# Causal attention and two local-attention layers on one core: another order of the sixteen chunks, and output copies placed by the planner

## The chip, the cores and the metric

The kernel runs on one core of a Trainium2 chip. The metric is the device time of one execution in microseconds (us); lower is better. Engines: TensorE (PE in rows; PEld is its weight load), VectorE (DVE), ScalarE (ACT), GpSimd (POOL), SyncE (SP).

## The reference

```python
x = x + attn(layernorm(x))      # S = 2048 tokens, 128 features, 16 heads of 8, rope, causal softmax
x = x + ffn(layernorm(x))       # two layers of local attention (window 64) and gated MLP
...
scores = jnp.einsum('bqhd,bkhd->bhqk', q, k) * scale
scores = jnp.where(causal, -jnp.inf, scores)
attn = jax.nn.softmax(scores, axis=-1)
out = jnp.einsum('bhqk,bkhd->bqhd', attn, v).reshape(B, S, H * Dh)
return out @ Wo.T
```

## The kernel before

The first part (to 69 us) projects, rotates and stacks queries and keys. The last part (from 472 us) closes the attention and runs the two layers. The change is in the part between, the core of the causal attention.

The core works in 16 chunks (q, g): q is one of four blocks of 512 queries, g one of four groups of four heads. `ORDER` lists the q of each chunk in the order in which they are done. A chunk of block q sees 4(q+1) tiles of 128 keys. Each chunk goes through these steps:

1. Max-score units. For a tile of 128 queries, a pair of heads, a block of up to 512 keys and a parity (which head of the pair), TensorE makes the scores (`max_scores`, L555; L539 adds the mask where the unit lies on the diagonal) and VectorE reduces them to a maximum (`take_max`, L678). After each query tile VectorE reduces the partial maxima (`row_max`, L685). A chunk has 16, 32, 48 or 64 units for q = 0 to 3; there are 640 in all, together as wide as 544 full ones.
2. Turn. When the row maxima of a chunk are complete, GpSimd splits them in two parts (L661 to L667), TensorE transposes them (`turn_max`, L596), ScalarE copies them (`copy_max`, L624), and SyncE sends them with four small DMAs into extra rows of the stacked queries (L701), so that the score matmul subtracts the maximum.
3. Scores. In step s (a tile of 128 keys) TensorE makes four transposed score tiles, one per head (`scores`, L571, with L539 on the diagonal, where tiles are 512, 384, 256, 128 wide), and ScalarE takes the exponential (`exps`, L634). There are 640 of them too.
4. Values. Per step TensorE multiplies the probabilities of the four heads with the values and accumulates into one bank of PSUM (`values`, L586). At the end of a chunk ScalarE copies this bank out (`copy_out`, L640); the values of the next chunk's first step wait for that copy.

Units run ahead of scores: while the scores of chunk k go on, VectorE reduces units of later chunks. Seven banks are shared between the two kinds. The order in which TensorE, ScalarE and VectorE issue all this is laid out when the kernel is built, by `Plan.lay`. It simulates the engines with fixed costs, and at each point it picks a unit, a score tile, a value step or a turn; a turn is possible once the chunk's units are done and `TURN_LAG` has passed, and a chunk's first score `ROWS_LAG` after its turn. Each engine then runs its list in order, with semaphores between them. Before, `copy_out(k - 1)` had a fixed place in ScalarE's list, after the four exponentials of the first step of chunk k, and the planner knew of it only as half a microsecond added there.

Of the kernel before, what the change touches and what calls it, by code (L numbers as in the profile page):

```python
# [45 lines left out]
ORDER = (0, 0, 1, 1, 2, 2, 2, 3, 2, 3, 3, 1, 3, 1, 0, 0)  # L46
# [15 lines left out]
TURN_LAG, ROWS_LAG, FILLED, FREED = 1.2, 3.5, 0.2, 0.15  # L62


class Plan:


    def __init__(self):
        self.units = [(k, t, pair, c, par) for k, (q, g) in enumerate(CHUNKS)
                      for t in range(TPB * q, TPB * (q + 1)) for pair in (2 * g, 2 * g + 1)  # L70
                      for c in range(t // TPB + 1) for par in range(2)]
        self.steps = [(k, kt) for k, (q, g) in enumerate(CHUNKS) for kt in range(TPB * (q + 1))]
        self.steps_through = [sum(TPB * (q + 1) for q, g in CHUNKS[:k + 1]) for k in range(NC)]
        self.units_before = [[[] for j in range(4)] for s in self.steps]
        self.turn_after_unit, self.turn_after_scores = {}, {}
        self.values_after_unit, self.values_after_scores = {}, {}
        self.par, self.score_slot, self.scores_done = ([[] for s in self.steps] for i in range(3))
        self.turn_slot = []
        self.unit_bank, self.slot_bank, self.unit_prior, self.slot_prior = [], [], [], []
        self.lay()  # L80

    def lay(self):
# [5 lines left out]
        item, scored = 0, [0, 0]  # L88
        free = {b: (0.0, None) for b in range(BANKS)}
# [26 lines left out]
        while item < 4 * len(steps):  # L116
# [14 lines left out]
            if len(values_end) < s and (len(values_end) < s - 1 or j >= 1):  # L131
                values_at = max(pe, *rows, slot_end[self.score_slot[len(values_end)][3]] + FREED)
# [5 lines left out]
            if turn_at <= first + 0.1:  # L138
# [8 lines left out]
                slot_end.append(max(pe + 0.2, back(slot_end, 1)) + 0.5)  # L147
# [11 lines left out]
            elif values_now or score_at > first + 0.1:  # L159
# [4 lines left out]
                values_end.append(pe + 0.1)  # L164
                if self.units_before[s][j]:
# [3 lines left out]
            else:  # L169
# [7 lines left out]
                start = max(rows[par] + FILLED, back(slot_end, 1))  # L177
                if s >= DEPTH and j == 0:
                    start = max(start, values_end[s - DEPTH])
                if kt == 0 and j == 3:  # L180
                    start += 0.5 * (k >= 1)
                b = take(self.slot_bank, self.slot_prior)
                slot_end.append(start + 0.075 + 0.43 * (1 - off))
                free[b] = (slot_end[-1], (SLOT, len(slot_end)))
# [29 lines left out]
def first_attention(nc, ctx, a, keep):  # L214
# [317 lines left out]
    with nc.Block() as block:  # L532
# [86 lines left out]
        def _(act):  # L619
# [22 lines left out]
            for s, (k, kt) in enumerate(steps):  # L642
                for j in range(4):
# [3 lines left out]
                    exps(s, j)  # L647
                    if (s, j) in plan.turn_after_scores:
                        copy_max(plan.turn_after_scores[s, j])
                if kt == 0 and k >= 1:  # L650
                    copy_out(k - 1)
# [1132 lines left out]
```

## Time and profile before

| | us |
|---|---|
| median of 3 runs | 881.93 (881.47 to 883.05) |
| the profiled execution | 881.03 |
| its span | 879.2 |
| TensorE busy, share of the span | 798.2, 91% |
| VectorE busy | 657.0, 75% |
| ScalarE busy | 589.0, 67% |
| GpSimd busy | 328.0, 37% |

The span is what the profiler sees of the profiled execution, 1.8 us less than that execution's own time. Busy shares are means over three parts with different limits; a busy TensorE isn't one at its peak.

### The profile page before, as it was taken

What the parts mean: (1) busy time and instruction counts of PE and PEld (TensorE: products, weight loads), DVE (VectorE), ACT (ScalarE), POOL (GpSimd) and SP (SyncE); (2) the same over time, 40 slices, a digit from 0 to 9 for tenths busy, and PEclk for the clock granted to TensorE, in tenths of its full rate; (3) what the DMA queues carried; (4) which work ended last, traced back from release to release, by engine and by line L of the source; (5) the groups of instructions that cost most, each with busy time, mean ns of one, the idle gap of its engine ahead of it and who ended that gap; (6) DMA issues with size and microseconds to landing.
All of it is one profiled execution on the core that took longest, in us unless ns stands there. A gap on an engine that the chain in (4) does not pass through costs nothing. (4 is left out here: it accounts for less than half of the span.)

```text
span 879.2 us, 20142 instructions
## 1 busy us (share of the span) xinstructions
PE 798.2 (91%) x7712; PEld 426.4 (49%) x7712; DVE 657.0 (75%) x1310; ACT 589.0 (67%) x1324; POOL 328.0 (37%) x288
## 2 busy tenths in 40 slices
PE   5768899999989999999999779999999899999987
PEld 2324333234323333334436546666766466666754
DVE  6778889889989999999702676878665668787542
ACT  4662476778848888888995467676763477776631
POOL 4420000000000000000001899999753998898240
PEclk9985979799969999999999999999999999999999
DMA  6000000000000000000003311111230011111101
GB/s 194 1 1 2 2 1 2 1 2 2 1 1 2 1 2 1 2 1 2 3 2 138 127 35 34 38 42 33 48 113 2 13 41 41 39 42 36 30 19 37
DMA packets 26531, 24.96 MB, mean 28 GB/s; under 512 B 12442, under 2 KB 19908, under 8 KB 26180
## 3 DMA queue, kind: packets, MB, share of 16 engines
q1 hardware_dynamic: 26436, 23.67, 9.9%
q8 instruction: 62, 1.02, 0.5%
q14 instruction: 33, 0.27, 0.1%
HBM read 12.13 MB, written 1.05 MB: 15 GB/s over the span
## 5 line engine op out<-in xcount | busy, mean ns | idle before, releaser
L678 DVE TENSOR_REDUCE max_part<-ps 128x1 f32<-128x512 f32 (+3 forms) x640 | 342.8, 602 | 25.5 <-PE ps L555 12.2
L634 ACT ACTIVATE probs<-ps 128x512 f32<-128x512 f32 (+3 forms) x640 | 289.4, 550 | 65.2 <-PE ps L571 37.8
L555 PE MATMUL ps<-k_stack,q_stack 48*128 48x512 bf16 (+3 forms) x640 | 166.3, 375 | 5.8 <-ACT probs L634 2.0
L571 PE MATMUL ps<-q_stack,k_stack 50*128 50x512 bf16 (+3 forms) x640 | 165.0, 366 | 6.4 <-DMA q_stack<-max_rows 4.8
L586 PE MATMUL ps<-probs,v_rows 128*32 128x512 f32 (+3 forms) x1280 | 154.8, 557 | 2.6 <-ACT early L640 1.6
L661 POOL CAST max_high<-max_neg 128x16 bf16<-128x16 f32 x16 | 3.1, 196 | 367.3 <-DVE max_neg L685 367.3
L1486 POOL TENSOR_TENSOR norms<-norms,minus_half 128x16 f32<-128x16 f32 x32 | 93.7, 2929 | 2.7
L555 PEld LDWEIGHTS ps<-k_stack,q_stack 48*128 48x128 bf16 x640 | 48.9, 97 | 92.0 <-DVE max_part L678 42.4
L571 PEld LDWEIGHTS ps<-q_stack,k_stack 50*128 50x128 bf16 x640 | 47.7, 95 | 89.1 <-DVE max_part L678 39.3
L1562 DVE TENSOR_TENSOR early<-ps,xpos_tab 128x512 f32<-128x512 f32 x64 | 41.5, 687 | 54.0 <-PE ps L1133 48.7
L1478 POOL TENSOR_TENSOR early<-early 128x1024 f32<-128x1024 f32 x32 | 75.5, 2361 | 13.7 <-DVE early L1549 13.7
L1376 ACT ACTIVATE probs_l<-ps,nmax 128x128 f32<-128x128 f32 x256 | 71.3, 380 | 12.0 <-DVE nmax L1576 11.7
L1116 PE MATMUL ps<-wqkv,h_t 128*128 128x512 f32 x128 | 67.1, 612 | 3.7 <-DVE early L1612 2.5
L1384 ACT ACTIVATE probs_t<-ps 128x512 f32<-128x512 f32 x64 | 38.8, 606 | 38.7 <-PE ps L1172 38.7
L1492 POOL TENSOR_TENSOR early<-early,norms 128x1024 f32<-128x1024 f32 x32 | 60.9, 1902 | 4.6
L539 PE MATMUL ps<-mask_q,identb 64*128 64x128 bf16 x512 | 59.6, 232 | 0.0
L539 PE MATMUL ps<-mask_k,identb 64*128 64x128 bf16 x512 | 50.7, 219 | 0.0
L1234 PE MATMUL ps<-early,w 128*128 128x512 f32 (+1 forms) x96 | 45.6, 604 | 2.4 <-DVE hidden L1624 2.1
L1133 PE MATMUL ps<-ident,early 128*128 128x128 f32 x256 | 39.3, 276 | 7.9 <-ACT q_t L1359 3.6
L539 PEld LDWEIGHTS ps<-mask_q,identb 64*128 64x128 bf16 x512 | 40.5, 104 | 11.9 <-issue 2.7
L1399 ACT ACTIVATE gate<-ps,b 128x512 f32<-128x512 f32 (+1 forms) x24 | 16.4, 685 | 43.5 <-PE ps L1234 43.5
L1576 DVE TENSOR_REDUCE nmax<-ps 128x8 f32<-128x1024 f32 x32 | 38.9, 1217 | 8.7 <-PE ps L1158 8.7
(123 smaller groups left out, 1312.6 us busy)
## 6 DMA issues: line engine op xcount, KB each, us to landing
v_shifted<-v_l SPq DMA_DIRECT2D x62, 130.0 KB, 2.3
early<-in_rope SPq DMA_DIRECT2D x4, 512.0 KB, 7.6
xpos_tab<-in_xpos SPq DMA_DIRECT2D x2, 1024.0 KB, 6.5
wqkv<-in_wqkv SPq DMA_DIRECT2D x2, 768.0 KB, 7.5
xpos_tab<-in_xpos SPq DMA_DIRECT2D x2, 768.0 KB, 9.6
x_rows<-in_x SPq DMA_DIRECT2D x4, 256.0 KB, 3.8
q_stack<-max_rows SPq DMA_DIRECT2D x64, 2.0 KB
early<-xa SPq DMA_DIRECT2D x32, 32.0 KB
```

The costliest lines, as they stand in the source:

```text
L539: mm = pe.matmul(dst, identb[rows, half, :], mask[rows, half, :], start=False, stop=half == 1)
L555: mm = pe.matmul(dst, qs[own(par), pair, t // TPB, t % TPB * P:(t % TPB + 1) * P], ks[own(par), pair, c, 0:keys], start=True, stop=not diag)
L571: mm = pe.matmul(dst, ks[own_with_max(par), pair, kt // TPB, kt % TPB * P:(kt % TPB + 1) * P], qs[own_with_max(par), pair, q, off:BLK], st ...
L586: mm = pe.matmul(ps[VW * j:VW * (j + 1), OB, off:BLK], v[:, kt, 4 * g + j, :], probs[:, s % DEPTH, j // 2, j % 2, 0:BLK - off], start=kt = ...
L634: act.activation(probs[:, s % DEPTH, j // 2, par, 0:BLK - off], ps[:, plan.slot_bank[plan.score_slot[s][j]], 0:BLK - off], ACT.Exp, scale= ...
L678: dve.tensor_reduce(mpart[:, t % 2, 2 * par + pair % 2, c:c + 1], ps[:, plan.unit_bank[n], 0:width(n)], X_AXIS, ALU.max).then_inc(s_smr, 1)
L1116: mm = pe.matmul(ps[:, QK + i, :], hT[:, at:at + P], w["wqkv"][:, layer, i * INNER:(i + 1) * INNER], start=True, stop=True)
L1234: mm = pe.matmul(ps[0:rows, HID_BANKS[n % 2][i], :], w["w1"][:, layer, at:at + rows], hnT[:, b, :], start=True, stop=True)
L1376: act.activation(sub[:, t % 2, par, n, :], ps[:, SC + par, n * KEYS:(n + 1) * KEYS], ACT.Exp, bias=nmax[:, t % 2, par, n:n + 1]).then_inc( ...
L1478: pool.tensor_tensor(rot[t % 2], turned[t % 2], rot[t % 2], ALU.add).then_inc(s_sum, 1)
L1486: pool.tensor_tensor(norm[:, t % 2, 1, :], norm[:, t % 2, 0, :], half[:, :], ALU.pow).then_inc(s_inv, 1)
L1492: pool.tensor_tensor(both, both, norm[:, t % 2, 1, :].rearrange("p (i h) -> p i h", i=2).unsqueeze(3) .to_broadcast([P, 2, LH, LD]), ALU.m ...
```

## The change

`ORDER` puts the chunks in nearly ascending size: two chunks of the first block, two of the second, a first, a second, a first, two of the third, a second, then the four longest in one row, and two of the third block last. Output copies become work of ScalarE in the planner: `act` is the time at which ScalarE is free, it takes 0.6 for each copy, and the first values of a chunk are planned no earlier than the copy of the chunk before has ended. `place_copies` then puts each copy behind the first exponential that follows the chunk's last values in TensorE's order.

```diff
-ORDER = (0, 0, 1, 1, 2, 2, 2, 3, 2, 3, 3, 1, 3, 1, 0, 0)
+ORDER = (0, 0, 1, 1, 0, 1, 0, 2, 2, 1, 3, 3, 3, 3, 2, 2)
...
+    def place_copies(self):
+
+        at, ended = {}, None
+        for s in range(len(self.steps)):
+            for j in range(4):
+                for n in self.units_before[s][j]:
+                    for done in self.values_after_unit.get(n, ()):
+                        assert ended is None or self.steps[done][1]
+                        ended = self.steps_through.index(done + 1) if done + 1 in self.steps_through else ended
+                if ended is not None:
+                    at[s, j], ended = ended, None
+                for done in self.values_after_scores.get((s, j), ()):
+                    assert ended is None or self.steps[done][1]
+                    ended = self.steps_through.index(done + 1) if done + 1 in self.steps_through else ended
+        return at
...
             if len(values_end) < s and (len(values_end) < s - 1 or j >= 1):
-                values_at = max(pe, *rows, slot_end[self.score_slot[len(values_end)][3]] + FREED)
+                at = len(values_end)
+                values_at = max(pe, *rows, slot_end[self.score_slot[at][3]] + FREED)
+                if steps[at][1] == 0:
+                    values_at = max(values_at, copied + FREED) if copy_from is None else 1e9
...
                 values_end.append(pe + 0.1)
+                if at + 1 in self.steps_through:
+                    copy_from = pe + 0.2
...
-                start = max(rows[par] + FILLED, back(slot_end, 1))
+                start = max(rows[par] + FILLED, act)
                 if s >= DEPTH and j == 0:
                     start = max(start, values_end[s - DEPTH])
-                if kt == 0 and j == 3:
-                    start += 0.5 * (k >= 1)
                 b = take(self.slot_bank, self.slot_prior)
                 slot_end.append(start + 0.075 + 0.43 * (1 - off))
+                act = slot_end[-1]
+                if copy_from is not None:
+                    act = copied = max(act, copy_from) + 0.6
+                    copy_from = None
...
                     exps(s, j)
+                    if (s, j) in plan.copy_after_exps:
+                        copy_out(plan.copy_after_exps[s, j])
                     if (s, j) in plan.turn_after_scores:
                         copy_max(plan.turn_after_scores[s, j])
-                if kt == 0 and k >= 1:
-                    copy_out(k - 1)
             copy_out(NC - 1)
```

The lines of the changed kernel stand 26 further down: L555 becomes L581, L571 L597, L586 L612, L596 L622, L539 L565, L624 L650, L634 L660, L640 L666.

The first place is on TensorE, where the maxima of a fourth-block chunk are turned. Before, this is around the turn (L596) of chunk 7, the first of the fourth block; only max-score units (L555, with their mask, L539) stand between the scores of chunk 6 and those of chunk 7 (L571):

```order
L555 MATMUL ps<-k_stack,q_stack 128x512 x4
L555 MATMUL ps<-k_stack,q_stack 128x128
L539 MATMUL ps<-mask_q,identb 128x128 x2
L596 MATMUL ps<-ident,max_two 8x128 x4
L555 MATMUL ps<-k_stack,q_stack 128x128
L539 MATMUL ps<-mask_q,identb 128x128 x2
L555 MATMUL ps<-k_stack,q_stack 128x512 x4
...
L555 MATMUL ps<-k_stack,q_stack 128x512 x4
L571 MATMUL ps<-q_stack,k_stack 128x512 x3
```

After, the first chunk of the fourth block is chunk 10, and this is TensorE's program from its turn (L622) to its first scores (the last row of L597):

```order
L622 MATMUL ps<-ident,max_two 8x128 x4
L581 MATMUL ps<-k_stack,q_stack 128x512 x2
L597 MATMUL ps<-q_stack,k_stack 128x128
L565 MATMUL ps<-mask_k,identb 128x128 x2
L597 MATMUL ps<-q_stack,k_stack 128x128
...
L581 MATMUL ps<-k_stack,q_stack 128x512 x6
L581 MATMUL ps<-k_stack,q_stack 128x128
L565 MATMUL ps<-mask_q,identb 128x128 x2
L597 MATMUL ps<-q_stack,k_stack 128x512 x3
```

Before, 22 units stand in a row without a score, on both sides of the turn; after, 8, and scores of chunk 9 go on past the turn.

The second place is on TensorE too, between the last values of a chunk and the first of the next. Before, from chunk 4 (first row) to chunk 5 (last row):

```order
L586 MATMUL ps<-probs,v_rows 32x128 x4
L571 MATMUL ps<-q_stack,k_stack 128x512 x2
L555 MATMUL ps<-k_stack,q_stack 128x256
L539 MATMUL ps<-mask_q,identb 128x128 x2
L555 MATMUL ps<-k_stack,q_stack 128x256
L539 MATMUL ps<-mask_q,identb 128x128 x2
L571 MATMUL ps<-q_stack,k_stack 128x512
L586 MATMUL ps<-probs,v_rows 32x512 x4
```

After, from chunk 7 to chunk 8, which are of the same block as those:

```order
L612 MATMUL ps<-probs,v_rows 32x128 x4
L597 MATMUL ps<-q_stack,k_stack 128x512 x2
L581 MATMUL ps<-k_stack,q_stack 128x512
L565 MATMUL ps<-mask_q,identb 128x128 x2
L581 MATMUL ps<-k_stack,q_stack 128x512
L565 MATMUL ps<-mask_q,identb 128x128 x2
L597 MATMUL ps<-q_stack,k_stack 128x512
L581 MATMUL ps<-k_stack,q_stack 128x512
L597 MATMUL ps<-q_stack,k_stack 128x512
L581 MATMUL ps<-k_stack,q_stack 128x512
L612 MATMUL ps<-probs,v_rows 32x512 x4
```

Between the two value steps there are five units and scores before, and eight after. Of ScalarE's copy of the bank: before, it stands behind the four exponentials of chunk 5's first step, whose scores TensorE issued ahead of the first row shown (two of the four of the second step follow that row); after, it stands behind the exponential of the first score tile of these rows.

The third place is the end of ScalarE's program in the core. Before, from the output copy (L640) of chunk 12 on; L634 are exponentials:

```order
L640 ACTIVATE early<-ps 128x512
L634 ACTIVATE probs<-ps 128x512 x16
L634 ACTIVATE probs<-ps 128x384 x4
L634 ACTIVATE probs<-ps 128x256 x4
L634 ACTIVATE probs<-ps 128x128 x4
L634 ACTIVATE probs<-ps 128x512 x4
L640 ACTIVATE early<-ps 128x512
L634 ACTIVATE probs<-ps 128x384 x4
L634 ACTIVATE probs<-ps 128x256 x4
L634 ACTIVATE probs<-ps 128x128 x4
L634 ACTIVATE probs<-ps 128x512 x4
L640 ACTIVATE early<-ps 128x512
```

After, from the copy of the last maxima (L650) to the last output copy (L666):

```order
L650 ACTIVATE max_rows<-ps 8x512
L660 ACTIVATE probs<-ps 128x512 x12
L660 ACTIVATE probs<-ps 128x384 x4
L660 ACTIVATE probs<-ps 128x256 x4
L660 ACTIVATE probs<-ps 128x128 x4
L660 ACTIVATE probs<-ps 128x512 x7
L666 ACTIVATE early<-ps 128x512
L660 ACTIVATE probs<-ps 128x512 x29
L660 ACTIVATE probs<-ps 128x384 x4
L660 ACTIVATE probs<-ps 128x256 x4
L660 ACTIVATE probs<-ps 128x128 x4
L666 ACTIVATE early<-ps 128x512
```

Before, the end holds three short chunks with a copy after each; after, one and a half chunks of the third block, with more tiles of full width.

## Rows read from the trace of the kernel before

**Rows 1.** Windows: start, end, length, busy us of each engine (instructions), clock, DMA.

```profile
core 0: us, PE busy (x) PEld busy (x) DVE busy (x) ACT busy (x) POOL busy (x), PEclk, DMA share, GB/s
69.00:437.00 368.00, 350.03 (x3251) 136.99 (x3250) 343.24 (x704) 271.08 (x584) 9.20 (x45) 0.93 0.01 2
437.00:472.00 35.00, 31.56 (x396) 11.83 (x389) 0.00 (x0) 33.40 (x89) 0.63 (x4) 1.00 0.01 2
```

**Rows 2.** Timeline where the core ends: start, length, instruction, idle before, releaser.

```profile
471.12 0.60 ACT L640 ACTIVATE early<-ps 128x512 f32<-128x512 f32 x1 [0.55 <-PE ps L586]
...
471.99 0.15 POOL L850 MEMSET h_t<- 128x65 f32 x1 [34.22 <-POOLq L532]
```

**Rows 3.** Waits of VectorE, 69 to 437: us in total, times, longest.

```profile
DVE max_part L678 <- PE ps L555: 12.2, 22, 2.2
DVE max_part L678 <- PE ps L539: 11.8, 21, 1.8
```

**Rows 4.** Windows of the core, columns as in group 1.

```profile
124.00:437.00 313.00, 302.06 (x2801) 113.77 (x2805) 295.04 (x590) 246.88 (x529) 6.96 (x34) 0.96 0.01 2
...
150.00:167.00 17.00, 14.51 (x97) 4.77 (x93) 14.54 (x32) 8.27 (x16) 0.61 (x3) 0.70 0.01 1
245.00:263.00 18.00, 14.76 (x91) 5.11 (x88) 15.36 (x33) 8.29 (x17) 0.61 (x3) 0.62 0.00 1
92.00:108.00 16.00, 13.41 (x160) 6.62 (x156) 14.66 (x33) 6.77 (x18) 0.61 (x3) 1.00 0.00 1
124.00:140.00 16.00, 15.54 (x163) 6.68 (x167) 14.55 (x31) 12.59 (x31) 0.21 (x1) 1.00 0.01 3
188.00:196.00 8.00, 7.03 (x54) 1.73 (x46) 5.71 (x13) 5.47 (x11) 0.00 (x0) 0.79 0.01 2
196.00:236.00 40.00, 39.36 (x370) 14.57 (x366) 39.07 (x75) 34.82 (x73) 0.61 (x3) 1.00 0.01 1
296.00:348.00 52.00, 51.09 (x453) 17.54 (x451) 51.43 (x96) 45.75 (x94) 0.61 (x3) 1.00 0.01 2
348.00:420.00 72.00, 70.77 (x705) 27.69 (x701) 68.66 (x140) 60.20 (x132) 1.84 (x9) 1.00 0.01 2
420.00:437.00 17.00, 17.00 (x182) 7.35 (x185) 14.84 (x43) 15.17 (x31) 1.23 (x6) 1.00 0.01 3
```

**Rows 5.** Timeline where chunk 7's maxima are turned, columns as in group 2.

```profile
247.49 1.02 PE L596 MATMUL ps<-ident,max_two 128*8 128x128 f32 x4 [2.35 <-POOL max_two L667]
...
253.25 1.57 ACT L634 ACTIVATE probs<-ps 128x512 f32<-128x512 f32 x3 [4.12 <-PE ps L571]
...
256.83 1.94 PE L586 MATMUL ps<-probs,v_rows 128*32 128x512 f32 x8
...
259.77 1.35 DVE L678 TENSOR_REDUCE max_part<-ps 128x1 f32<-128x256 f32 x3 [1.79 <-PE ps L539]
```

**Rows 6.** ScalarE's waits at copies, TensorE's for them, and chunk 4's copy in time.

```profile
  PE ps L586: 3.5, 5
...
  PE ps L586: 1.6, 3
...
189.82 0.60 ACT L640 ACTIVATE early<-ps 128x512 f32<-128x512 f32 x1 [0.97 <-PE ps L586]
...
190.96 0.29 PE L555 MATMUL ps<-k_stack,q_stack 48*128 48x256 bf16 x2 [0.89 <-ACT probs L634]
...
194.40 0.69 DVE L678 TENSOR_REDUCE max_part<-ps 128x1 f32<-128x512 f32 x1 [2.25 <-PE ps L555]
```

**Rows 7.** Timeline of ScalarE in the tail, columns as in group 2.

```profile
436.55 3.04 ACT L634 ACTIVATE probs<-ps 128x512 f32<-128x512 f32 x6 [0.33 <-PE ps L571]
439.43 0.57 ACT L624 ACTIVATE max_rows<-ps 8x512 bf16<-8x512 f32 x1
...
461.06 5.55 ACT L634 ACTIVATE probs<-ps 128x384 f32<-128x384 f32 x16
466.49 0.61 ACT L640 ACTIVATE early<-ps 128x512 f32<-128x512 f32 x1
```

More of the change, by code:

```diff
@@ L80, in __init__ @@
         self.lay()
+        self.copy_after_exps = self.place_copies()
+    def place_copies(self):
[12 more added lines that the diff above has]
+        return at
     def lay(self):
@@ L88, in lay @@
         item, scored = 0, [0, 0]
+        act, copy_from, copied = 0.0, None, 0.0
         free = {b: (0.0, None) for b in range(BANKS)}
@@ L146, in lay @@
                 b = take(self.slot_bank, self.slot_prior)
-                slot_end.append(max(pe + 0.2, back(slot_end, 1)) + 0.5)
+                slot_end.append(max(pe + 0.2, act) + 0.5)
+                act = slot_end[-1]
                 free[b] = (slot_end[-1], (SLOT, len(slot_end)))
@@ L176, in lay @@
                 self.scores_done[s].append(scored[par])
-                start = max(rows[par] + FILLED, back(slot_end, 1))
+                start = max(rows[par] + FILLED, act)
                 if s >= DEPTH and j == 0:
                     start = max(start, values_end[s - DEPTH])
-                if kt == 0 and j == 3:
-                    start += 0.5 * (k >= 1)
                 b = take(self.slot_bank, self.slot_prior)
                 slot_end.append(start + 0.075 + 0.43 * (1 - off))
+                act = slot_end[-1]
+                if copy_from is not None:
+                    act = copied = max(act, copy_from) + 0.6
+                    copy_from = None
                 free[b] = (slot_end[-1], (SLOT, len(slot_end)))
```

## The prediction

> **What bounds the kernel now.** I read the windows of the whole execution first [rows 1]. The first attention's core runs from 69 to 472 us; what follows, 472 to 879, is untouched by the change. In the core there are two stretches of different nature. From 69 to 437 VectorE has reductions to do and is busy 343.24 of 368.00 us: it idles 24.8 us in all. From 437 to 472 it does nothing, and ScalarE is busy 33.40 of 35.00 us with the last exponentials. So the end of the core is: start + VectorE's work + VectorE's idle time + the tail of exponentials left when the last reduction is done. The work is the same before and after (640 reductions and 64 small ones), so only the idle time and the tail can move. GpSimd, idle for 34 us, starts its first instruction of the next block at 471.99, just after the last output copy (471.12 for 0.60): the next block starts when the core ends [rows 2]. What the core gains, the execution gains.
>
> Then I asked what VectorE waits for from 69 to 437: only for max-score matmuls, 24.0 us in 43 waits [rows 3]. A wait for TensorE is not yet a cause, so I cut the stretch into windows and read VectorE's busy time beside TensorE's granted clock [rows 4]. The loss (length less busy time) is uneven:
> - 124 to 437: 18.0 us of the 24.8, which leaves 6.8 for 69 to 124, the start.
> - 150 to 167: 2.5 us, clock 0.70; 245 to 263: 2.6 us, clock 0.62; 188 to 196: 2.3 us, clock 0.79.
> - 92 to 108 and 124 to 140, small chunks in the scores at full clock: 1.3 and 1.5 us of 16, 9 and 10% of the busy time.
> - 420 to 437, small chunks in the reductions under scores of a long one: 2.2 us, 15% of it, with TensorE busy all 17 us.
> - 196 to 236: 0.9 of 40 (2.4%); 296 to 348: 0.6 of 52 (1.1%); 348 to 420: 3.3 of 72 (4.9%).
>
> The two dips at 150 and 245 have one cause [rows 5]. Chunk 7 is a long one and chunk 6 a shorter: the scores of chunk 6 are exhausted before chunk 7's row maxima are known. TensorE issues only units, waits 2.35 us for GpSimd's split of the maxima, and ScalarE idles 4.12 us until chunk 7's first scores. In this window the granted clock has a mean of 0.62, between the levels of 1.2 and 2.4 GHz. When the scores are back, a set of value matmuls takes 1.94 us and VectorE waits 1.79 us behind it. The dip at 188 is another kind [rows 6]: ScalarE's program stands at the output copy of chunk 4, idles 0.97 us until the last value matmuls of that chunk are done, and so holds back exponentials; TensorE waits 0.89 us for them, the clock's mean over this window is 0.79, and VectorE idles 2.25 us.
>
> **The order of chunks.** Nothing is added or removed: 640 max-score units, 640 score tiles, 160 value steps, 16 turns, 16 copies, 64 small transfers on SyncE's queue, each turn's four still in the order of the chunks. By the order of TensorE's program both kernels are the same up to the 53rd unit and then differ by a few places until the 96 units of the first four chunks, which are the same ones, are out. I take the 6.8 us up to 124 us as they are, and price VectorE's idle time after that. Before it is 313.00 - 295.04 = 18.0 us [rows 4].
>
> After, there are no stretches of 18 and 22 units without a score (before chunks 4 and 7); what remains of the kind is the start, with its 34 and 19 units, and one of 8 units before chunk 10. VectorE's 295 us of work there fall into two parts. The small part is units 105 to 211, done under scores of chunks 2 to 6, which are all of the first two blocks: 107 of 640 units and 88 of 544 full widths, so about 343.24 x 0.165 = 56 us. The loss under small chunks was 9 to 10% of the busy time in two places and 15% in a third; I take 10%, 5.6 us, with 4.9% (2.7 us) and 15% (8.4 us) as bounds. The other part is 295 - 56 = 239 us of reductions of the third and fourth block, nearly all under scores of the same kinds. I take 2.4% (196 to 236), 5.7 us; the bounds are 1.1% and 4.9%, so 2.6 and 11.7 us. The 8 units before chunk 10 take about 5 us of reductions, against 22 units in the dip at 245, which cost 2.6 us: I take half, 1.3, between 0 and 2.6. Sum 12.6 us, so 5.4 us less than now (bounds 5.3 to 22.7, which is 12.7 less to 4.7 more).
>
> **The tail.** From the order of TensorE's program the last unit is followed by 85 scores before and 80 after. Width decides: before 37 are 512 wide and 48 are narrower (16 each of 384, 256, 128), after 56 and 24. On ScalarE [rows 7] a run of six wide ones starts at 436.55 and ends in the next start at 439.43: 0.48 us each. Sixteen with four of each width go from 461.06 to 466.49, 5.43 us, so one of each narrow width costs together (5.43 - 4 x 0.48)/4 = 0.88 us. Check on the trace: at 437 one of the 37 was done, so 36 x 0.48 + 16 x 0.88 = 31.4, three output copies and one copy of maxima at about 0.48 to the next start 1.9, sum 33.3, with 1.2 us of idle time in these rows 34.5; the trace has 471.12 - 437 = 34.1. After, by the same prices and one wide one done: 55 x 0.48 + 8 x 0.88 = 33.4, one output copy and one of maxima 1.0, sum 34.4. The tail is 1.1 us longer, and I keep 0 to 3 for it. The last chunk is now of the third block, but its maxima aren't late: 24 score tiles stand between its turn and its first score, 8 x 0.48 + 5.43 = 9.3 us of exponentials, against 5.8 us from the transpose at 247.49 to the first exponential at 253.25 [rows 5].
>
> **The output copies.** Each costs ScalarE 0.60 us [rows 6], before and after. What moves is the place. Before, ScalarE reached a copy after the first step's four exponentials of the next chunk, which at 8 of the first 12 chunk ends was ahead of the chunk's last values in TensorE's order: it waited, 3.5 us in 5 waits over the core, and TensorE waited for copies 1.6 us in 3 waits [rows 6]. After, the copy stands behind an exponential whose score was issued after the last values, so by the in-order queues ScalarE doesn't wait for it; between a chunk's last values and the next one's first stand 7 to 11 units and scores instead of 3 to 11, as long as reductions run. The direct price is nil to a gain of 1.6 us; ScalarE has 97 us to spare from 69 to 437 [rows 1], which hides the rest. Without that cover 15 copies of 0.6 would cost 9 us. What the edit decides is whether dips like the one at 188 come again. By the places I take none, and have none in the sum. Of before, 1 of 9 chunk starts with scores in front had such a dip; after, 12 are of this kind.
>
> By these rows each window with a clock under 1.00 is one in which TensorE waited or had units alone: it is busy 14.51 of 17 and 14.76 of 18 us there, and 39.36 of 40 in the one at 196 [rows 4]. The Trainium skill ("TensorE: Matmul & The Clock Gate", the section on the HAM clock gate) says the throttled state is the default and activity releases it: the trace agrees, with 0.62 to 0.79 where the engine waits and 1.00 where it is kept busy; by this rule too the two dips go with their starvations. The same page (section "A second HAM failure mode: psum-queue depth-cycling") tells of a kernel whose engine idles briefly between groups while it cycles through PSUM banks, so that the clock swings; this speaks against packing small chunks. By this rule the small part would run like rival 2 below, by the rows at 92 and 124 it stays at 1.00.
>
> **Sum.** -5.4 + 1.1 = -4.3 us. On the profiled execution, 881.03 us (span 879.2 and 1.8 around it), that gives 876.7; it is 0.9 under the median of the runs, 881.93, so I forecast 877.6 us, 0.5% less than that median.
>
> **Rivals.**
> 1. No change: the small part loses 15% (8.4 us), the rest 3.5%, between the 2.4 and 4.9% of the rows (8.4 us), and the dip before chunk 10 its 1.3: 18.1 us, the present loss, paid in small pieces. With the tail 881.9 + 1.1 = 883.0; with the rest at 3.0% 881.8. For it: 420 to 437, where TensorE was busy throughout, and 32 masked score tiles more than before now lie under the reductions rather than in the tail. Against it: 196 to 236, where a chunk end fell too, and the loss was 2.4%.
> 2. Slower: the clock falls at the new chunk ends. Chunks 2 to 6 end every 16 or 32 score tiles, 5.4 to 13.1 us of exponentials by the prices above. Each dip costs 2.3 to 2.6 us [rows 4]. Two would leave nothing (-4.3 + 2 x 2.4 = +0.5, 882.4); from three on it is slower, and with four it is 881.9 - 4.3 + 9.6 = 887. For it: the dip at 188, which needed only 0.89 us of waiting. Against it: the copies no longer stand where ScalarE waits, and 92 to 108 and 124 to 140 held chunk ends at clock 1.00.
> 3. Better than the sum: 4.9% in the small part, 1.1% in the other, no dip: 5.3 us, -12.7 + 1.1 = -11.6, so 870. For it: 296 to 348. Against it: every small stretch of before.
> 4. The change of copies does nothing by itself and a boundary dip comes once, as before: -4.3 + 2.3 = -2.0, 880.
>
> **Numbers.** The sum's case 0.45; rival 3, in whole or half (870 to 875), 0.15; rival 4, 0.12; rival 1, 0.13; rival 2, 0.15. The predicted time is the first one's. From 872 to 884 leaves out the far half of rivals 2 and 3. A measurement of this kernel tells about 0.2%, 1.8 us, from no change. Faster than 880.2: 0.45 + 0.15 and most of rival 4's 0.12, 0.71. Within 0.2%: 0.15. Slower: 0.14.
>
> **What would show it.** VectorE's last reduction ends near 431.6, and its idle time from 69 us on is about 19 us instead of 24.8. The granted clock stays at 1.00 from about 124 us on but for one possible dip when chunk 10's maxima are turned (near 290 us). ScalarE's copies show no wait for value matmuls but the last. The tail, from last reduction to last output copy, is 35 to 36 us instead of 34.1. The stretch after the core keeps its 407 us. The prediction is wrong if the part from 124 to 240 us shows dips at chunk ends, if VectorE's loss there passes 15%, or if the tail grows because ScalarE lags when the last unit is issued.

## The result, and the profile after

| | us |
|---|---|
| before, median of 4 runs | 882.45 (881.47 to 883.05) |
| after, median of 4 runs | 869.76 (868.75 to 870.39) |
| ratio | 0.9863, 95% interval 0.9846 to 0.988 |
| profiled execution of after, its span | 868.75, 867.0 |

The change takes 1.4% off; 877.6 had been forecast, with 872 as the lower end. The page of the kernel after, its span and the busy time of each engine:

```profile
span 867.0 us, 20142 instructions
...
PE 791.0 (91%) x7712; PEld 425.5 (49%) x7712; DVE 656.2 (76%) x1310; ACT 588.8 (68%) x1324; POOL 328.3 (38%) x288
...
L704 DVE TENSOR_REDUCE max_part<-ps 128x1 f32<-128x512 f32 (+3 forms) x640 | 342.2, 602 | 15.4 <-PE ps L581 7.0
```

The work of VectorE is the same, 656 us. What shrank is its idle time before the reductions (the third figure of the group's row), 25.5 us before and 15.4 now.

Windows of the kernel after; columns as in [rows 1]:

```profile
69.00:124.00 55.00, 49.20 (x477) 24.69 (x474) 49.00 (x121) 24.56 (x57) 2.47 (x12) 0.75 0.01 2
69.00:426.00 357.00, 343.97 (x3331) 139.34 (x3326) 342.41 (x703) 269.57 (x592) 9.27 (x45) 0.95 0.01 2
124.00:426.00 302.00, 294.77 (x2857) 114.65 (x2853) 293.40 (x583) 245.02 (x536) 6.80 (x33) 0.99 0.01 2
124.00:180.00 56.00, 54.85 (x626) 25.16 (x624) 53.77 (x119) 41.35 (x100) 1.85 (x9) 1.00 0.01 2
124.00:209.00 85.00, 82.79 (x895) 36.27 (x892) 81.98 (x177) 65.59 (x152) 3.09 (x15) 1.00 0.01 2
209.00:262.00 53.00, 52.55 (x532) 21.24 (x530) 52.10 (x103) 42.69 (x96) 1.01 (x5) 1.00 0.01 2
262.00:278.00 16.00, 14.11 (x109) 4.83 (x109) 13.99 (x29) 9.45 (x21) 0.22 (x1) 0.79 0.01 2
278.00:426.00 148.00, 145.33 (x1327) 52.32 (x1323) 145.33 (x278) 127.29 (x269) 2.47 (x12) 1.00 0.01 2
426.00:461.00 35.00, 31.78 (x316) 9.37 (x312) 0.17 (x1) 34.34 (x81) 0.62 (x3) 1.00 0.01 2
461.00:867.00 406.00, 369.99 (x3792) 256.75 (x3792) 267.92 (x502) 246.06 (x595) 293.15 (x209) 1.00 0.19 49
```

VectorE's stretch now ends at 426 instead of 437 [rows 1]. From 124 us on it loses 302.00 - 293.40 = 8.6 us, where it lost 18.0 [rows 4]. From 124 to 209, the stretch of small chunks, it loses 3.0 of 85 us at a clock of 1.00, 2.2 of them up to 180, where the 211th unit is reduced. One dip is left, 262 to 278, with clock 0.79 and 2.0 us lost. The dips at 150, 188 and 245 of before are gone.

The waits of the kernel after (waiting group, what for: us in total, times, longest), to be set beside [rows 3] and [rows 6]:

```profile
PE ps L612 <- ACT early L666: 1.2, 1, 1.2
...
ACT early L666 <- PE ps L612: 0.5, 1, 0.5
...
DVE max_part L704 <- PE ps L581: 7.0, 16, 0.9
DVE max_part L704 <- PE ps L565: 6.3, 9, 1.9
```

VectorE waits for max-score matmuls 13.3 us in 25 waits instead of 24.0 in 43. ScalarE no longer waits at an output copy, but at the last. TensorE waits for one copy, and that in the tail.

The timeline of the kernel after, VectorE's in the dip and at its end, ScalarE's in the tail, and GpSimd's next block (start, duration, and in brackets the idle time before):

```profile
269.58 0.69 DVE L704 TENSOR_REDUCE max_part<-ps 128x1 f32<-128x512 f32 x1 [0.52 <-PE ps L581]
...
273.67 1.95 DVE L704 TENSOR_REDUCE max_part<-ps 128x1 f32<-128x512 f32 x4 [0.94 <-PE ps L581]
276.10 2.48 DVE L704 TENSOR_REDUCE max_part<-ps 128x1 f32<-128x512 f32 x4 [0.47 <-PE ps L581]
...
426.01 0.17 DVE L711 TENSOR_REDUCE max_neg<-max_part 128x4 f32<-128x12 f32 x1
...
441.68 0.67 ACT L666 ACTIVATE early<-ps 128x512 f32<-128x512 f32 x1
...
460.48 0.60 ACT L666 ACTIVATE early<-ps 128x512 f32<-128x512 f32 x1 [0.54 <-PE ps L612]
461.35 0.15 POOL L876 MEMSET h_t<- 128x65 f32 x1 [34.34 <-POOLq L558]
```

So the tail of exponentials, from the last reduction's end (426.18) to the start of the last copy, is 34.3 us; before it was 471.12 - 436.95 = 34.2 [rows 2], 436.95 being where VectorE's list ended. The spans, 879.2 and 867.0, differ by 12.2 us: 10.7 in VectorE's stretch, 1.6 in what follows the core, nothing in start and tail.

### The profile page after: what moved, and what is told of

Read it like the earlier page. It is cut to its first block and busy times, and to the rows that moved or that the text cites. A ratio compares the mean times of both kernels' runs of the same rounds, so it can differ in the third digit from the quotient of the medians.

```text
span 867.0 us, 20142 instructions
## 1 busy us (share of the span) xinstructions
PE 791.0 (91%) x7712; PEld 425.5 (49%) x7712; DVE 656.2 (76%) x1310; ACT 588.8 (68%) x1324; POOL 328.3 (38%) x288
## 5 line engine op out<-in xcount | busy, mean ns | idle before, releaser
L704 DVE TENSOR_REDUCE max_part<-ps 128x1 f32<-128x512 f32 (+3 forms) x640 | 342.2, 602 | 15.4 <-PE ps L581 7.0
L660 ACT ACTIVATE probs<-ps 128x512 f32<-128x512 f32 (+3 forms) x640 | 290.0, 557 | 68.8 <-PE ps L597 34.9
L581 PE MATMUL ps<-k_stack,q_stack 48*128 48x512 bf16 (+3 forms) x640 | 161.2, 366 | 4.4 <-DVE max_part L704 1.9
L597 PE MATMUL ps<-q_stack,k_stack 50*128 50x512 bf16 (+3 forms) x640 | 157.4, 360 | 5.2 <-DMA q_stack<-max_rows 4.4
L612 PE MATMUL ps<-probs,v_rows 128*32 128x512 f32 (+3 forms) x1280 | 152.6, 549 | 2.4 <-ACT early L666 1.2
L581 PEld LDWEIGHTS ps<-k_stack,q_stack 48*128 48x128 bf16 x640 | 49.1, 96 | 86.9 <-DVE max_part L704 43.2
L597 PEld LDWEIGHTS ps<-q_stack,k_stack 50*128 50x128 bf16 x640 | 45.5, 94 | 85.8 <-ACT probs L660 48.1
L565 PE MATMUL ps<-mask_q,identb 64*128 64x128 bf16 x512 | 58.6, 229 | 0.0
L565 PE MATMUL ps<-mask_k,identb 64*128 64x128 bf16 x512 | 51.7, 219 | 0.0
L565 PEld LDWEIGHTS ps<-mask_q,identb 64*128 64x128 bf16 x512 | 40.8, 102 | 12.7 <-issue 2.6
```

What stands on the lines that cost most here:

```text
L565: mm = pe.matmul(dst, identb[rows, half, :], mask[rows, half, :], start=False, stop=half == 1)
L581: mm = pe.matmul(dst, qs[own(par), pair, t // TPB, t % TPB * P:(t % TPB + 1) * P], ks[own(par), pair, c, 0:keys], start=True, stop=not diag)
L597: mm = pe.matmul(dst, ks[own_with_max(par), pair, kt // TPB, kt % TPB * P:(kt % TPB + 1) * P], qs[own_with_max(par), pair, q, off:BLK], st ...
L612: mm = pe.matmul(ps[VW * j:VW * (j + 1), OB, off:BLK], v[:, kt, 4 * g + j, :], probs[:, s % DEPTH, j // 2, j % 2, 0:BLK - off], start=kt = ...
L660: act.activation(probs[:, s % DEPTH, j // 2, par, 0:BLK - off], ps[:, plan.slot_bank[plan.score_slot[s][j]], 0:BLK - off], ACT.Exp, scale= ...
L704: dve.tensor_reduce(mpart[:, t % 2, 2 * par + pair % 2, c:c + 1], ps[:, plan.unit_bank[n], 0:width(n)], X_AXIS, ALU.max).then_inc(s_smr, 1)
```

## The experiments

All are compared with the kernel before in the same batch. Below, "the account" is the planner's account of output copies: the copy takes 0.6 us of ScalarE, and a chunk's first values are planned after it. "Idle" is VectorE's idle time before its reductions, as in the group's row above. Two theories were at stake. **Order**: the gain comes from where the long chunks stand, and the copies are worth nothing. **Account**: copies that TensorE must wait for are what costs, and the account is what removes them. Later runs add theories C (the account acts by holding back a chunk's first values) and D (it acts by ScalarE's time in the plan).

A "starvation" is a run of units without a score between them: ScalarE has no exponentials to do. A "dip" is a stretch with a granted clock under 1.00.

| run | ratio (95% interval) | median us | idle | TensorE's waits for copies: us, times | tail |
|---|---|---|---|---|---|
| place only | 1.0053 (1.0034 to 1.0073) | 884.77 | 26.7 | 11.0, 9 | 39.1 |
| old order | 1.0052 (1.003 to 1.0074) | 884.48 | 28.5 | 3.8, 3 | 37.5 |
| new order, old costs | 0.9991 (0.9971 to 1.0011) | 879.60 | 22.5 | 7.3, 7 | 37.2 |
| long chunk early | 1.0057 (1.0035 to 1.008) | 885.47 | 17.9 | 3.2, 2 | 46.4 |
| no wait rule | 1.0049 (1.0032 to 1.0066) | 885.06 | 28.0 | 12.8, 13 | 37.0 |
| copy free of time | 0.9982 (0.9966 to 0.9999) | 878.61 | 20.9 | 1.7, 1 | 36.9 |
| short chunks last | 0.9964 (0.9945 to 0.9982) | 876.73 | 19.8 | 2.5, 2 | 35.5 |
| longest last | 0.9901 (0.988 to 0.9922) | 871.19 | 16.6 | 1.0, 1 | 38.2 |
| the change again | 0.9859 (0.9836 to 0.9883) | 869.43 | 16.8 | 1.2, 1 | 34.3 |
| one third-block chunk before | 0.9931 (0.9903 to 0.9958) | 873.77 | 19.1 | 1.7, 1 | 35.2 |
| first block spread | 0.9855 (0.983 to 0.9879) | 868.93 | 14.6 | 1.2, 1 | 36.4 |
| more delay | 0.9935 (0.9914 to 0.9956) | 875.22 | 20.4 | 1.2, 1 | 35.9 |

Before itself has idle 25.5, tail 34.2, and TensorE's waits for copies are 1.6 us in 3; all 3 lie in the tail. In the stretch of reductions no value matmul of before waited for a copy. An edit of the planner also lays out the whole list anew: in front of chunk 10 the change has 8 units without a score, more delay 12, "new order, old costs" and "copy free of time" 16, "no wait rule" 21. So no ratio above is the effect of one wait alone.

### The parts apart

**Place only.** `place_copies` added to the kernel before; order and planner costs as they were.

```diff
                     exps(s, j)
+                    if (s, j) in plan.copy_after_exps:
+                        copy_out(plan.copy_after_exps[s, j])
...
-                if kt == 0 and k >= 1:
-                    copy_out(k - 1)
```

> The order of chunks and the planner's costs of before; only the place of the output copies in ScalarE's list is the new one (behind the first exponential after the chunk's last values). Theory A, the order did it: the copies are hidden anyway, 881 to 883 us, the dip at 188 us stays. Theory B, the copies did it: ScalarE no longer waits at the copies, the dip at 188 (2.25 us of VectorE's idle time) and part of the small waits go, 876 to 880 us.

It was slower by 0.5%, which neither theory had in its range. ScalarE stops waiting for values, but the values now wait for ScalarE. TensorE's waits for output copies in this run, the longest in its timeline, and the window where before had the dip at 188:

```profile
PE ps L603 <- ACT early L657: 11.0, 9, 2.2
```

```profile
447.39 1.15 PE L603 MATMUL ps<-probs,v_rows 128*32 128x512 f32 x8 [2.21 <-ACT early L657]
```

```profile
188.00:196.00 8.00, 7.53 (x60) 2.01 (x60) 7.18 (x15) 6.71 (x14) 0.00 (x0) 1.00 0.01 2
```

The cost is in the tail: three of the nine waits lie there (2.21, 1.97 and 1.97 us), and it is 39.1 us instead of 34.2. The stretch of reductions got shorter, 366.2 us instead of 368.0, and the dip at 188 is gone: clock 1.00, 0.8 us lost instead of 2.3. So in this profile the new place takes a dip out of the reductions and costs more than that at the three chunk ends of the old order's tail.

**Old order.** All of the change but `ORDER`.

```diff
-ORDER = (0, 0, 1, 1, 0, 1, 0, 2, 2, 1, 3, 3, 3, 3, 2, 2)
+ORDER = (0, 0, 1, 1, 2, 2, 2, 3, 2, 3, 3, 1, 3, 1, 0, 0)
```

> Everything of the change but the order of chunks: the planner's new account of the copies and their new place, with the old order. Theory A: still 880 to 883 us, since both long stretches of units without a score (17 and 20 units) are in it. Theory B: 870 to 875 us.

The account does what it should (no wait for a copy is left in the reductions; all 3 lie in the tail), and the kernel is still slower than before by 0.5%, outside the ranges of both theories. In the profile it is 5.0 us slower: 3.3 of them in the tail (37.5 us instead of 34.2, with those 3 waits), 1.6 in the reductions (369.6 us instead of 368.0). In the reductions the cost sits where chunks 4 and 7 are turned, behind 17 and 20 units without a score. Windows of this run, then VectorE's and TensorE's timeline there:

```profile
158.70:173.70 15.00, 14.99 (x86) 4.41 (x85) 11.26 (x23) 10.32 (x20) 0.00 (x0) 0.68 0.00 1
248.70:263.70 15.00, 14.10 (x70) 3.97 (x69) 10.98 (x24) 7.88 (x16) 0.00 (x0) 0.50 0.01 2
```

```profile
255.21 1.93 PE L612 MATMUL ps<-probs,v_rows 128*32 128x512 f32 x8
...
258.14 1.35 DVE L704 TENSOR_REDUCE max_part<-ps 128x1 f32<-128x256 f32 x3 [1.81 <-PE ps L565]
...
260.17 1.93 PE L612 MATMUL ps<-probs,v_rows 128*32 128x512 f32 x8
...
262.67 2.22 DVE L704 TENSOR_REDUCE max_part<-ps 128x1 f32<-128x512 f32 x4 [1.91 <-PE ps L581]
```

Each dip costs 3.7 and 4.0 us (length less VectorE's busy time) instead of the 2.5 and 2.6 of before [rows 4]: at chunk 7 two sets of value matmuls, and not one [rows 5], run at the lower of the two clock levels, 1.93 us a set instead of 1.06, and VectorE waits behind each.

**New order, old costs.** The order and `place_copies`, with the planner's costs of before; the edit is against the changed kernel.

```diff
-                if steps[at][1] == 0:
-                    values_at = max(values_at, copied + FREED) if copy_from is None else 1e9
...
-                    act = copied = max(act, copy_from) + 0.6
...
+                if kt == 0 and j == 3:
+                    start += 0.5 * (k >= 1)
```

> The new order and the new place of the copies, but the planner's costs of before (half a microsecond at a fixed place). Its list has 16 units without a score before chunk 10 and 7 before chunk 8, where the changed kernel has 8 and none. Theory A: most of the gain is there, 871 to 873 us, the difference to 869.8 being the longer starvation. Theory B, the planner's account of the copies is what keeps small chunks cheap: VectorE loses 10% under them and the time is 876 to 879 us.

(The 7 units stand before chunk 7, not 8.) The new order with the new place of the copies gives nothing that can be told from no change; its 879.60 us are just above theory B's range. Its waits for copies, two windows that answer to 124 to 209 and 278 to 426 of after, and one chunk end in the first of them:

```profile
PE ps L603 <- ACT early L657: 7.3, 7, 2.8
```

```profile
123.30:209.70 86.40, 82.71 (x893) 35.19 (x888) 79.83 (x171) 65.07 (x151) 2.47 (x12) 0.98 0.01 2
284.00:432.40 148.40, 143.80 (x1317) 51.65 (x1313) 144.10 (x277) 126.49 (x266) 2.50 (x13) 1.00 0.01 2
```

```profile
164.10 1.93 PE L603 MATMUL ps<-probs,v_rows 128*32 128x512 f32 x8 [1.30 <-ACT early L657]
...
166.61 2.21 DVE L695 TENSOR_REDUCE max_part<-ps 128x1 f32<-128x512 f32 x4 [2.39 <-PE ps L572]
```

VectorE loses 6.6 us (8.2% of its busy time) in the small part, where the change loses 3.0, and 4.3 (3.0%) in the other, where the change loses 2.7. At the chunk end shown TensorE waits 1.30 us for the copy, the set of values behind it runs at the lower clock level, and VectorE waits 2.39 us. The rest of the difference to the change is 1.8 us between these two windows, with the 16 units (4.7 us lost where the change loses 2.9), 1.6 us in the second window, and a tail of 37.2 us instead of 34.3. The new order together with the old fixed place of the copies was not run. `place_copies` changes ScalarE's list alone, so TensorE's list would be the one of this run; but in before, with that place, no values in the reductions waited for a copy. What the order is worth without any change to the copies is therefore open.

**No wait rule.** The change without the rule on first values; the 0.6 of ScalarE's time stays.

```diff
-                if steps[at][1] == 0:
-                    values_at = max(values_at, copied + FREED) if copy_from is None else 1e9
```

> The changed kernel without one rule of its planner: a chunk's first values are no longer held back until the output copy of the chunk before is planned to have ended. ScalarE's time still counts the copy. Between a chunk's last values and the next one's first there are then 3 to 5 units and scores at most chunk ends, where the changed kernel has 7 to 11. Theory C, the gap between those two value steps is what the planner's account buys: TensorE waits for copies about 1 us at each of 10 chunk ends, and the time is 1.0 to 1.4% over the changed kernel (ratio to the kernel before 0.996 to 1.000). Theory D, it is ScalarE's time in the account: the ratio stays at 0.986 to 0.989.

It was 0.5% slower than before, so 1.9% above the change: more than the 1.0 to 1.4% of theory C, and the largest effect of an edit of the planner here. TensorE's waits for copies in this run, in total and in its timeline, and VectorE's timeline in the same stretch:

```profile
PE ps L610 <- ACT early L664: 12.8, 13, 2.2
```

```profile
158.38 1.06 PE L610 MATMUL ps<-probs,v_rows 128*32 128x512 f32 x8 [1.19 <-ACT early L664]
...
186.34 1.06 PE L610 MATMUL ps<-probs,v_rows 128*32 128x512 f32 x8 [0.72 <-ACT early L664]
...
160.34 4.56 DVE L702 TENSOR_REDUCE max_part<-ps 128x1 f32<-128x512 f32 x10 [1.73 <-PE ps L579]
...
188.29 4.56 DVE L702 TENSOR_REDUCE max_part<-ps 128x1 f32<-128x512 f32 x10 [0.91 <-PE ps L579]
```

The pairs are to be read together: TensorE stops 1.19 us at 158.38, then does the values (1.06), and the reduction at 160.34 has waited 1.73 us; 0.72 becomes 0.91. All 12 waits before the tail have such a partner 1.4 to 2.5 us later. The partners sum to 11.4 us; this run's idle time is 12.6 us above the change's (28.0 - 15.4). VectorE has little slack, so what stops TensorE's queue at a chunk end stops the reductions. The match isn't exact: part of the partners' time would have been there anyway, and one of them (1.54 us) lies in the dip behind the 21 units. Its windows, the same two parts and that dip:

```profile
125.80:212.00 86.20, 80.62 (x890) 34.87 (x885) 79.21 (x169) 64.02 (x149) 2.48 (x12) 1.00 0.01 2
300.00:440.70 140.70, 134.61 (x1235) 49.36 (x1227) 133.82 (x256) 116.78 (x247) 2.47 (x12) 1.00 0.01 2
275.00:289.00 14.00, 12.92 (x79) 3.78 (x79) 10.30 (x21) 8.98 (x18) 0.00 (x0) 0.62 0.01 1
```

Small part: 7.0 us lost (8.8%). Rest: 6.9 (5.1%). The clock is 1.00 in both, so this loss, 4.0 and 4.2 us above the change's, is no clock loss. The dip behind the 21 units costs 3.7 us, 1.7 more than the change's.

**Copy free of time.** The rule stays, the copy takes no ScalarE time.

```diff
-                    act = copied = max(act, copy_from) + 0.6
+                    copied = max(act, copy_from) + 0.6
```

> The changed kernel with the other half of the planner's account taken out: the first values still wait for the planned end of the copy, but the copy takes none of ScalarE's time in the plan. The gap between the value steps is 9 to 13 units and scores; its list has 16 units without a score before chunk 10, where the changed kernel has 8. Theory C: ratio 0.987 to 0.990 (only the longer starvation is added, about 1 to 2 us). Theory D: ratio 0.996 to 1.000.

The ratio is in theory D's range, though the run above had borne out theory C: without either half of the account the gain is lost, and the two losses don't add up to that of the whole. The waits for copies stay away (one, in the tail), yet the idle time is 5.5 us above the change's and the tail 2.6 us longer. The dip before chunk 10, now behind 16 units, costs 3.4 us (262 to 284, clock 0.77) instead of 2.0; the rest was not traced, so whether the copy's time acts by itself or by the longer starvation is open.

**More delay.** First values planned 0.6 behind the copy's end instead of `FREED` (0.15).

```diff
-                    values_at = max(values_at, copied + FREED) if copy_from is None else 1e9
+                    values_at = max(values_at, copied + 0.6) if copy_from is None else 1e9
```

> The changed kernel with a larger dose of its rule: the first values of a chunk are held back until 0.6 us after the planned end of the copy instead of 0.15. TensorE should then wait for no copy at all (1.2 us in one wait in the changed kernel). If the gap has to be just long enough, more of it only delays values and so exponentials (a step's probabilities have three buffers): 2 to 5 us more than the changed kernel, with 12 units without a score before chunk 10 instead of 8. If more is better: up to 1 us less.

More distance than a copy needs costs too, 0.7% over the change (5.8 us against the change again, where 2 to 5 had been expected), with the same single wait for a copy, in the tail, where none had been expected. VectorE's timeline where chunk 10 is turned shows a part of it, here behind 12 units without a score instead of 8:

```profile
274.34 1.02 DVE L704 TENSOR_REDUCE max_part<-ps 128x1 f32<-128x256 f32 x2 [1.40 <-PE ps L565]
...
278.88 1.29 DVE L704 TENSOR_REDUCE max_part<-ps 128x1 f32<-128x512 f32 x2 [1.72 <-PE ps L581]
280.69 1.35 DVE L704 TENSOR_REDUCE max_part<-ps 128x1 f32<-128x256 f32 x3 [0.52 <-PE ps L565]
```

That is 3.6 us against 1.9 in the dip of after. The rest of its 5 us is spread over many waits and was not traced further; the longer distance and the longer starvation weren't taken apart.

### Where the long chunks stand

**Long chunk early.** One of the fourth block moved to place 4.

```diff
-ORDER = (0, 0, 1, 1, 0, 1, 0, 2, 2, 1, 3, 3, 3, 3, 2, 2)
+ORDER = (0, 0, 1, 1, 3, 0, 1, 0, 2, 2, 1, 3, 3, 3, 2, 2)
```

> The changed kernel with one of the four longest chunks moved from place 13 to place 4, right behind the first four: ORDER 0,0,1,1,3,0,1,0,2,2,1,3,3,3,2,2. 36 units then stand without a score (VectorE's work of some 20 us) where the changed kernel has none, and 96 score tiles are left behind the last unit instead of 80, 88 of them counted in... 72 wide and 24 narrow. The tail alone is 16 wide tiles longer, 7.7 us. If starvation costs a dip of the clock of about 2.5 us whatever its length: 869.8 + 7.7 + 2.5 = 880. If each starved unit costs (ScalarE's lost time comes back at the end) it is all in the tail, and VectorE's idle time grows by less than 1 us: 878.

This was slower by 0.6%, some 5 us past both figures expected, with 36 units in a row without a score. A window over them, then ScalarE's timeline in it:

```profile
145.00:177.00 32.00, 28.55 (x214) 11.30 (x213) 29.21 (x66) 11.75 (x28) 1.23 (x6) 0.73 0.01 2
```

```profile
161.39 0.59 ACT L650 ACTIVATE max_rows<-ps 8x512 bf16<-8x512 f32 x1 [12.73 <-PE ps L622]
166.09 2.65 ACT L660 ACTIVATE probs<-ps 128x512 f32<-128x512 f32 x5 [4.12 <-PE ps L597]
```

VectorE loses only 2.8 us here, about what a dip behind 18 to 22 units cost in before. The price stands at the end: ScalarE idles 16.85 us in these two waits, has done 260.4 us of work when the last reduction ends instead of 269.7, and the tail is 46.4 us instead of 34.3. Of these 12.1 us, 9.7 are more work of ScalarE, 2.5 more idle time. So this starvation is paid twice, at once and in the tail. Shorter ones were not seen to be: behind 17 and 20 units, in the old order with the account, ScalarE had done 270.4 us of work by then.

Nor does the number of units tell what a dip costs at once. What goes with it is how many sets of full-width value matmuls run at the lower level (1.84 to 1.94 us a set instead of 1.06) before the clock is back, since VectorE waits behind each. With one set a dip cost 2.0 to 3.4 us (8 to 36 units: the change, before, new order old costs, copy free of time, this run); with two, 3.6 to 4.5 (12 to 21 units: more delay, old order, no wait rule, short chunks last).

**Short chunks last**, **longest last**, **one third-block chunk before** and **first block spread** change `ORDER` alone, in this sequence:

```diff
-ORDER = (0, 0, 1, 1, 0, 1, 0, 2, 2, 1, 3, 3, 3, 3, 2, 2)
+ORDER = (0, 0, 1, 1, 0, 1, 2, 2, 3, 3, 3, 3, 2, 2, 1, 0)
+ORDER = (0, 0, 1, 1, 0, 1, 0, 2, 2, 1, 2, 2, 3, 3, 3, 3)
+ORDER = (0, 0, 1, 1, 0, 1, 0, 2, 2, 1, 2, 3, 3, 3, 3, 2)
+ORDER = (0, 0, 1, 0, 1, 1, 0, 2, 2, 1, 3, 3, 3, 3, 2, 2)
```

> The changed kernel's planner with two of the short chunks at the end: ORDER 0,0,1,1,0,1,2,2,3,3,3,3,2,2,1,0. The tail behind the last unit is 48 wide and 36 narrow score tiles instead of 56 and 24: by the prices of the prediction 8 x 0.48 less, 4 x 0.88 more, the same within 0.4 us, with one more output copy. 21 units stand without a score before chunk 8, against 8. If a starvation of 20 units costs VectorE 2.5 us and chunk ends in the tail 1 to 2 us each: 4 to 6 us more than the changed kernel, ratio 0.991 to 0.993. If the place of the short chunks doesn't matter: 0.988.

> The changed kernel's planner with the four longest chunks last: ORDER 0,0,1,1,0,1,0,2,2,1,2,2,3,3,3,3. No stretch of more than 5 units without a score after the first four chunks, so the dip near chunk 10 is gone (2 us); the tail has 55 wide and 24 narrow score tiles, as many as the changed kernel's 56 and 24. Expected 1 to 2 us less than the changed kernel, ratio 0.984 to 0.986. If small-to-long order costs elsewhere: 0.987 to 0.990.

> The changed kernel's planner with one chunk of the third block ahead of the four longest and one behind them: ORDER 0,0,1,1,0,1,0,2,2,1,2,3,3,3,3,2. The longest stretch without a score after the start has 7 units, and the last chunk's maxima have 24 score tiles of time. If starvation and late maxima are the two causes that remain, the dip near chunk 10 goes without the tail's wait of the order with the longest last: 1 to 2 us under the changed kernel, ratio 0.984 to 0.986. If 7 units are enough for a dip: the same as the changed kernel.

> The changed kernel's planner with places 4 and 5 of the order exchanged: ORDER 0,0,1,0,1,1,0,2,2,1,3,3,3,3,2,2. It has 21 units without a score in the start instead of 19, and is otherwise laid out alike. Both theories: within 1.5 us of the changed kernel; a larger difference would mean that the place of single short chunks counts for more than starvation and the gap at chunk ends.

All four are faster than before. Short chunks last is 0.36% faster (0.7 to 0.9% had been expected), longest last 1.0% (expected 1.4 to 1.6%, and 1.0 to 1.3% as the other case). In longest last the stretch of reductions is as short as after (357.6 us), and the tail is 3.9 us longer, since the last chunk's maxima come late. ScalarE's timeline in that tail:

```profile
433.11 3.04 ACT L660 ACTIVATE probs<-ps 128x512 f32<-128x512 f32 x6 [2.04 <-PE ps L597]
...
441.70 22.59 ACT L660 ACTIVATE probs<-ps 128x512 f32<-128x512 f32 x51 [1.32 <-PE ps L597]
```

One third-block chunk before keeps half of the gain, where as much as the change or more had been expected. Its 7 units without a score, before chunk 11, were enough for a dip that cost 3.9 us, with three sets of values at 1.93, 1.93 and 1.66 us:

```profile
295.00:310.00 15.00, 15.00 (x83) 3.81 (x80) 11.08 (x24) 10.06 (x20) 0.00 (x0) 0.66 0.00 0
```

So a short starvation can cost more than a long one. First block spread can't be told from the change, as expected.

**The change again.** The changed kernel unaltered, as a check on what a batch and a profile vary by.

> The changed kernel itself, unaltered, beside the same runs of the kernel before as the next three, so that they can be compared with it. By its first runs the ratio is 0.986; between 0.985 and 0.988 here.

It repeats the ratio to 0.04%, as expected, and the profile to 1.4 us of idle time.

## Why the prediction was wrong

The direction and the places were right; the time was outside the range, 7.9 us under the sum on the profiled execution (868.75 against 876.7). Point by point:

- **The step that failed: "The direct price is nil to a gain of 1.6 us", with "none in the sum".** The prediction priced the copies by the waits that before shows [rows 6], 1.6 us in 3 waits of TensorE, all in the tail, and gave the whole gain to the order. In the new order, with the copies at their new place but the planner as it was, the waits are 7.3 us in 7, and the kernel is where it was (0.9991). So in the new order and with the new place, the account is worth 1.3%. Without its rule on first values alone the waits are 12.8 us in 13, and the kernel is 1.9% above the change (1.0049). In the old order, account and place together were worth less than nothing (1.0052), and the place alone too (1.0053), both for the most part by the tail. So the order with the new place doesn't give the gain without the account, nor the account without the order. What the order gives with the copies left wholly as they were stays open.
- **"I take 10%" for the small part, 5.6 us.** Units 105 to 211 stand from 124 to 180 us, and the loss is 56.00 - 53.77 = 2.2 us, 4.1% of the busy time, below even the bound of 4.9%. The 10% came from windows at 92 and 124, in the start or just behind it. After has nearly the same loss in the start (6.0 us of 55, where 6.8 had been taken) and little behind it, so those windows did not speak for small chunks in general. The low rate needs the account: over the longer stretch to about 210 us it was 3.7% after, and 8.2 and 8.8% without the account and without the rule on first values. Without the copy's time it was 5.3% (124 to 212).
- **"I take 2.4%" for the rest, 5.7 us.** Measured 8.6 - 2.2 - 2.0 = 4.4 us without the dip, within its bounds; on a busy time of 293.40 - 53.77 - 13.99 = 225.6 us that is 2.0%.
- **The dip before chunk 10, 1.3 us.** It is there, and cost 2.0, at clock 0.79. 8 units instead of 22 took only 0.6 us off the price of 2.6.
- **The tail, +1.1 us.** Measured +0.1: ScalarE's work in it grew by 0.8 us, and its idle time fell by 0.7, which the sum had left out.
- **The last stretch "keeps its 407".** It took 1.6 us less; see below.

Together: loss after 124 us 12.6 - 8.6 = 4.0 too much, start 0.8, tail 1.0, last stretch 1.6, and 0.8 by which VectorE was busy less (342.41 against 343.24), 8.2 us, of which 0.2 is the edges of the windows. The outcome has the number of rival 3 (870, given 0.15), but not its terms: the small part and the tail lost less than it had, the rest lost 2.0% instead of 1.1, and the dip came. It was set against "every small stretch of before"; those stretches belonged to a planner that did not know of copies.

Rival 2, slower by dips at new chunk ends, didn't come: 124 to 262 has a clock of 1.00. Its mechanism exists where the account is missing: in "new order, old costs" the chunk end at 164 has its values at 1.93 us a set behind a wait of 1.30, and VectorE waits 2.39. But a loss at chunk ends needs no fall of the clock: in the run without the rule, in 11 of the 12 places the set of values behind the wait takes 1.06 or 1.07 us, as at the upper level.

On the clock: 124 to 209 of after, the densest packing of small chunks, is at 1.00, and TensorE is busy 82.79 of 85 us. The Trainium skill ("TensorE: Matmul & The Clock Gate", section "A second HAM failure mode: psum-queue depth-cycling") tells of a kernel whose clock swings by brief idling between groups that cycle through PSUM banks. This trace doesn't show it: banks are cycled here at every unit and score, and after 124 us only the window with a starvation fell, 262 to 278.

## What to carry to other kernels

When a change both reorders work and teaches a planner a cost, price the cost in the new order, not from the waits of the old one: here the new order without the account was worth nothing, the account without the new order less than nothing, and together they gave 1.4%. Ask also in which stretch a wait lies: the new place of the copies, in the old order, took a dip of 2.3 us out of the reductions and made the tail 4.9 us longer. In an in-order queue that feeds an engine with little slack, a wait at a buffer's reuse comes out at that engine (1.19 us as 1.73, 0.72 as 0.91); plan the reuse just behind the copy, since less distance cost 1.9% and more 0.7%, in lists that were laid out anew each time. And don't price a starvation by its length: 7 units cost 3.9 us and 36 cost 2.8 at once, the latter with 12 us more in the tail.

## What was not expected of the hardware

What follows the core took 407.5 us in the profile before and 405.9 after, with the same instructions. Over the fourteen profiles it was about 405.8 (six times), about 407.5 (seven times) or 408.9 (once, short chunks last). One place that differs is a set of weight matmuls near the end. TensorE's timeline and the window around it, before:

```profile
855.48 3.70 PE L1246 MATMUL ps<-w,hidden 128*128 128x128 f32 x24
```

```profile
854.20:862.20 8.00, 8.00 (x37) 5.48 (x36) 1.98 (x3) 1.38 (x2) 4.63 (x4) 0.81 0.11 33
```

And after:

```profile
844.06 2.84 PE L1272 MATMUL ps<-w,hidden 128*128 128x128 f32 x24
```

```profile
842.00:850.00 8.00, 7.73 (x39) 5.15 (x40) 2.83 (x5) 1.38 (x2) 6.25 (x5) 1.00 0.23 66
```

The clock had a mean of 0.81 there before and 1.00 after. Both profiles of the changed kernel have the shorter value, but so have some kernels that were slower than before; whether the change has a part in it stays open. It also means that 1.6 of the 12.2 us may not belong to the change's own mechanism.
